# An expert search split into two groups of four, a reordered end stage and unrolled expert loops

**Profile.** One profiled execution on the slowest core, in us unless ns is written; L12 is line 12 of the kernel. 1 busy time (PEld: TensorE's weight loads), 2 busy tenths in 40 slices (PEclk: granted clock), 3 DMA queues, 4 the chain that ended last, 5 costly groups with the idle time before them and its releaser, 6 DMA issues.

```text
span 473.5 us, 5759 instructions
## 1 busy us (share of the span) xinstructions
PE 368.0 (78%) x1619; PEld 243.3 (51%) x1619; DVE 214.3 (45%) x681; ACT 146.7 (31%) x325; POOL 178.6 (38%) x280
## 2 busy tenths in 40 slices
PE   5899998879988840001369999999999999987830
PEld 3788875547776620000325647474756566552520
DVE  2555645667988767778630121213130301058220
ACT  1443323336766756000013030212112120318320
POOL 0000070003577882000360273735445362626753
PEclk9999998999999895555559999999999999998885
DMA  8834546100234334000030163423524262489531
GB/s 281 267 118 153 177 134 208 43 0 2 91 111 158 132 135 101 0 0 0 6 87 1 46 107 102 92 57 81 127 70 67 72 125 82 66 253 350 175 148 44
DMA packets 45512, 50.56 MB, mean 107 GB/s; under 512 B 8153, under 2 KB 38450, under 8 KB 45490
## 3 DMA queue, kind: packets, MB, share of 16 engines
q1 hardware_dynamic: 39538, 40.21, 26.0%
q0 software_dynamic: 5952, 10.10, 11.0%
HBM read 32.86 MB, written 17.43 MB: 106 GB/s over the span
## 4 chain that ended last, share of the span: by engine, by line
PE 59%; DVE 14%; POOL 10%; issue 6%; DMA 6%; ACT 2%; SPq 1%; POOLq 0%; DVEq 0%; ACTq 0%
PE ps L755 15%; PE ps L734 14%; PE ps L586 6%; PE ps L594 6%; PE ps L570 5%; DVE junk L959 4%; PE ps L708 3%; PE ps L670 3%; PE ps L657 3%; POOL rstd L1248 2%; DMA h_all<-ysum 2%; DMA out<-h_all 1%; POOL out L1352 1%; PE ps L721 1%; SPq L533 1%
## 5 line engine op out<-in xcount | busy, mean ns | idle before, releaser
L755 PE MATMUL ps<-wdn_s,ht_all 128*128 128x256 f32 (+1 forms) x384 | 97.1, 400 | 3.5 <-ACT ht_all L1190 2.0
L734 PE MATMUL ps<-xgt,wup_s 128*128 128x512 f32 (+1 forms) x192 | 90.1, 623 | 3.8 <-ACT ht_all L1190 2.5
L755 PEld LDWEIGHTS ps<-wdn_s,ht_all 128*128 128x128 f32 (+1 forms) x384 | 68.9, 192 | 30.0 <-issue 18.7
L1190 ACT ACTIVATE ht_all<-ps,bup_s 128x512 f32<-128x512 f32 (+1 forms) x48 | 32.9, 686 | 119.5 <-PE ps L734 119.3
L1292 POOL DMA_INDIRECT xg<-table,idx x32 | 34.1, 1066 | 92.0 <-DVE idx L1034 67.1
L1300 POOL DMA_INDIRECT ysum<-yb,idx_add x24 | 48.1, 2005 | 52.5 <-DVE idx_add L1050 39.1
L734 PEld LDWEIGHTS ps<-xgt,wup_s 128*128 128x128 f32 (+1 forms) x192 | 34.3, 186 | 55.1 <-issue 47.6
L1059 DVE TENSOR_SCALAR yb<-ps,gate 128x256 f32<-128x256 f32 x24 | 11.6, 484 | 62.8 <-PE ps L755 62.8
L570 PE MATMUL ps<-wqkv_s,heads 128*128 128x264 f32 x128 | 33.4, 409 | 7.1 <-DMA heads<-xt 5.2
L670 PE MATMUL ps<-wp_s,turned 128*128 128x264 f32 x128 | 35.1, 398 | 0.0
L570 PEld LDWEIGHTS ps<-wqkv_s,heads 128*128 128x128 f32 x128 | 25.8, 203 | 12.0 <-issue 7.4
(11 more groups left out here) (166 smaller groups left out, 508.9 us busy)
## 6 DMA issues: line engine op xcount, KB each, us to landing
wdn_s<-wdn SPq DMA_DIRECT2D x8, 640.0 KB
heads<-xt SPq DMA_DIRECT2D x8, 512.0 KB, 3.7
h_all<-x SPq DMA_DIRECT2D x8, 512.0 KB, 5.5
ht_all<-xtq SPq DMA_DIRECT2D x8, 512.0 KB, 3.6
table<-x SPq DMA_DIRECT2D x32, 128.0 KB, 1.7
ysum<-x SPq DMA_DIRECT2D x32, 128.0 KB, 1.8
h_all<-ysum SPq DMA_DIRECT2D x8, 512.0 KB, 8.1
out<-h_all SPq DMA_DIRECT2D x8, 512.0 KB, 6.1
```

The source lines that it names most:

```text
L734: mm = pe.matmul(ps[0:width, f % 2, :], wup_s[:, c, f * P:f * P + width], xgt[:, c, :], start=(c == 0), stop=(c == C - 1))
L755: mm = pe.matmul(ps[:, bank, 0:D], mid[0:rows_, f, j * P:(j + 1) * P], wdn_s[0:rows_, f, :], start=(f == 0), stop=(f == FT - 1))
L1190: act.activation(mid[0:width, f, :], ps[0:width, f % 2, :], ACT.Silu, bias=bup_s[0:width, bass.ds(g, 1), f:f + 1].rearrange("p a f -> p (a ...
```

**Old kernel.**

| | before |
|---|---|
| median of 3 runs | 472.81 us (472.04 to 473.58) |
| profiled execution, its own time | 475.33 us |
| its span in the profile | 473.5 us |
| PE busy | 368.0 us (78%) |
| DVE busy | 214.3 us (45%) |
| ACT busy | 146.7 us (31%) |
| POOL busy | 178.6 us (38%) |

**Computes.**

```python
x = layernorm(x + attention_block(x))           # x1, (4096, 256), f32
Sm = softmax(x1 @ Wr + br, axis=-1)             # (4096, 8)
G_t, idx_t = top_k(Sm.T, 512)                   # each expert picks its 512 tokens
tokens = x1[idx]                                # (512, 8, 256)
mid = silu(einsum('keh,ehf->kef', tokens, W_up[group]) + b_up[group])   # f = 682, two experts share W_up
out = einsum('kef,efh->keh', mid, W_down) + b_down
y = zeros.at[idx].add(G[..., None] * out)
return layernorm(x1 + y, axis=-1)
```

**Change tried.** The probabilities are kept as two groups of four experts, each turned to 128 partitions x 128 values. Experts 0 to 3 are searched first, on the high 14 bits as whole numbers and then on a key made of the low 16; VectorE counts two candidates, ScalarE the third by a sum of signs, and the next candidates come from the number of candidates kept. Experts 4 to 7 are searched in ten rounds of three bits, which are put between the steps of the first experts: two rounds ahead of expert 0, four in expert 0, four in expert 1, the choice in expert 2. Row numbers and gates have a buffer for each expert. In the end stage the block loads no longer wait for the gathered rows of expert 6, experts 6 and 7 use four PSUM banks, part of the factors moves from GpSimd to VectorE, expert 7's rows are normalised in two pairs on VectorE, and the loops over experts are unrolled. The table of positions `iotas` is made by GpSimd in the first stage. The declarations of buffers and semaphores are left out below.

```diff
+    sign = [1.0] * (CAND + 1) + [-1.0]
+    steps = sign + [KSEL - 0.5] * (CAND - 1) + [2.0 * KSEL - N - 1.0]
+    for base, bits in ((0, BITS - 16), (1, 16)):
+        for r in range(bits // RB + 1):
+            step = 1 << (bits - RB * (r + 1)) if r < bits // RB else 0
+            start = base if r == 0 else 0
+            steps += [step * g for g in sign]
+            steps += [start + step * q for q in range(CAND + 1)] + [0.5 - start - step * CAND]
...
+        def down_bank(e, j):
+
+            return (4, 5, 2, 3)[j] if e >= LATE else 4 + j % 2
...
             sp.wait_ge(s_ybfree, LATE + 2)
-            sp.wait_ge(s_gat[1], 16 * KT * G)
-            sp.wait_ge(s_ylate, 16 * KT)
             for b in range(NB):
                 tiles = slice(b * TB, (b + 1) * TB)
                 sp.dma_start(h_all[:, tiles, 0:D], ysum_t[:, tiles, :]).then_inc(s_yin[b], 16)
...
+                pe.wait_ge(s_prob, h + 1)
+                pe.transpose(ps[:, 7 * h, 0:P], prob[:, h].rearrange("p s e -> p (s e)"), ident).then_inc(s_svmm, 1)
+            for r in range(ROUNDS):
+                pe.wait_ge(s_cnt, r + 1)
+                pe.wait_ge(s_sign, r + 1)
+                pe.matmul(ps[:, 1, 0:CAND], same[:], cnt[:], start=True, stop=True).then_inc(s_tot, 1)
+
...
+            def count_second(r):
+
+                pe.wait_ge(s_cnt2, r + 1)
+                pe.matmul(ps[:, 7, 0:CAND2], same[:], cnt2[:], start=True, stop=True).then_inc(s_tot2, 1)
...
+                    if e < 2 and f in (3, FT - 1):
+                        count_second(2 + 4 * e + f // 4)
+                    if e == 2 and f == 1:
+                        totals_of(1)
+                    if e == 2 and f == 3:
+                        places_of(1)
+                if e + 2 < E and e != 2:
...
                 pe.wait_ge(s_wdn, 32 * e + 32)
                 for j in range(KT):
+                    bank = down_bank(e, j)
                     if last:
-                        bank = (4, 5, 2, 3)[j]
+                        pe.wait_ge(s_y, LATE * KT + (j + 3))
+                    elif e < LATE or j < 2:
+
+                        pe.wait_ge(s_y, e * KT + (j + 1))
                     else:
-                        bank = 4 + j % 2
-                    if not last or j < 2:
-
-                        pe.wait_ge(s_y, e * KT + (j + 1))
+
+                        pe.wait_ge(s_xt, C * E)
...
+                    if e < 2 and j % 2:
+                        count_second(4 + 4 * e + j // 2)
+                    if e == 2 and j == 0:
+                        lists(4)
...
+            for r in range(2):
+                count_second(r)
+            turn(0)
             lists(1)
-            turn(0, 0, True)
...
+            def count(r, values, at):
+                for q in range(CAND - 1):
+                    last = dve.tensor_scalar(junk[:, q, :], values, at[:, 1 + q:2 + q], 0.0, ALU.is_ge, ALU.add,
                                              accum_out=cnt[:, q:q + 1])
                 last.then_inc(s_cnt, 1)
+
+            def step_on(r, line, at):
+                now = S_ROUND + 2 * LANES * line
+                dve.scalar_tensor_tensor(out=ahead[:], in0=stp[:, S_SIGN:S_SIGN + LANES], scalar=at[:, 0:1],
+                                         in1=stp[:, now + 3 * LANES:now + 4 * LANES], op0=ALU.mult, op1=ALU.add).then_inc(s_ahead, 1)
                 dve.wait_ge(s_tot, r + 1)
-                dve.scalar_tensor_tensor(out=thr[:, 1:1 + CAND], in0=ps[:, 1, 0:CAND], scalar=KSEL - 0.5,
-                                         in1=cand[:].bitcast(F32), op0=ALU.is_ge, op1=ALU.mult).then_inc(s_kept, 1)
-                dve.wait_ge(s_kept, r + 1)
-                dve.tensor_reduce(thr[:, 0:1], thr[:], AX.X, ALU.max).then_inc(s_thr, 1)
-
-
+                dve.scalar_tensor_tensor(out=kept[:], in0=ps[:, 1, 0:CAND], scalar=1.0, in1=stp[:, S_LIMIT:S_LIMIT + CAND],
+                                         op0=ALU.mult, op1=ALU.is_ge, accum_out=level[:]).then_inc(s_level, 1)
+                dve.wait_ge(s_ahead, r + 1)
+                dve.wait_ge(s_level, r + 1)
+                dve.scalar_tensor_tensor(out=cand[:], in0=stp[:, now:now + LANES], scalar=level[:, 0:1], in1=ahead[:],
+                                         op0=ALU.mult, op1=ALU.add).then_inc(s_cand, 1)
+                dve.wait_ge(s_cand, r + 1)
+
+            def start_of(line):
+                now = S_ROUND + 2 * LANES * line + LANES
+                return stp[:, now:now + LANES]
...
+                at = cand[:] if r else start_of(0)
+                count(r, high, at)
+                if r == 0:
+                    dve.tensor_scalar(low_i, bits, 65535, None, ALU.bitwise_and).then_inc(s_low, 1)
+                if r == 1:
+                    dve.wait_ge(s_low, 1)
+                    dve.tensor_scalar(low, low_i, 1.0, None, ALU.add).then_inc(s_low, 1)
+                step_on(r, r, at)
+
+            dve.tensor_scalar(over, high, cand[:, 0:1], ABOVE, ALU.is_gt, ALU.mult).then_inc(s_key_low, 1)
+            dve.wait_ge(s_low, 2)
+            dve.scalar_tensor_tensor(out=low_key, in0=high, scalar=cand[:, 0:1], in1=low,
+                                     op0=ALU.is_equal, op1=ALU.mult).then_inc(s_key_low, 1)
+            dve.wait_ge(s_key_low, 2)
+            dve.tensor_tensor(low_key, low_key, over, ALU.add).then_inc(s_key_low, 1)
+            dve.wait_ge(s_key_low, 3)
+
+            for r in range(HIGH, ROUNDS):
+                at = cand[:] if r > HIGH else start_of(HIGH + 1)
+                count(r, low_key, at)
+                step_on(r, r + 1, at)
+
...
+            def guess(r):
+
+                dve.wait_ge(s_thr2, r + 1)
+                at = S_STEP2 + r * CAND2
+                dve.tensor_tensor(cand2[:], thr2[:, 0:1].bitcast(I32).to_broadcast([P, CAND2]), stp[:, at:at + CAND2].bitcast(I32),
+                                  ALU.bitwise_or).then_inc(s_cand2, 1)
+                dve.wait_ge(s_cand2, r + 1)
+                for q in range(CAND2):
+                    last = dve.tensor_scalar(junk2[:, q, :], sv2[:], cand2[:, q:q + 1].bitcast(F32), 0.0, ALU.is_ge, ALU.add,
+                                             accum_out=cnt2[:, q:q + 1])
+                last.then_inc(s_cnt2, 1)
+
...
+            def expert(e):
+                if e == 2:
+                    dve.wait_ge(s_thr2, ROUNDS2 + 1)
+                    choose(1, sv2[:], thr2[:, 0:1])
+                    gates(e + 1)
+                    spread(e + 2)
+                else:
+                    spread(e + 2)
+                    if e < 2:
+                        for r in range(2 + 4 * e, 4 + 4 * e):
+                            guess(r)
+                            settle(r)
+                    numbers(e + 2)
+                    gates(e + 1)
                 dve.wait_ge(s_ybfree, e + 2)
                 for j in range(KT):
+                    if e < 2 and j % 2:
+                        guess(4 + 4 * e + j // 2)
                     dve.wait_ge(s_dmm, KT * e + (j + 1))
-                    dve.tensor_scalar(yb[:, j, :], ps[:, 4 + j % 2, 0:D], gate[:, k, j:j + 1], None, ALU.mult).then_inc(s_y, 1)
+                    dve.tensor_scalar(yb[:, j, :], ps[:, 4 + j % 2, 0:D], gate[:, e, j:j + 1], None, ALU.mult).then_inc(s_y, 1)
+                    if e == 2 and j == 0:
+                        numbers(e + 2)
+                    if e < 2 and j % 2:
+                        settle(4 + 4 * e + j // 2)
             dve.sem_inc(s_y, 2)
             dve.wait_ge(s_iotas, 1)
             spread(0)
-            numbers(0, 0)
+            numbers(0)
+            dve.wait_ge(s_svmm, 2)
+            dve.tensor_copy(sv2[:], ps[:, 7, 0:P]).then_inc(s_sv2, 1)
+            dve.wait_ge(s_sv2, 1)
+            for r in range(2):
+                guess(r)
+                settle(r)
             spread(1)
-            numbers(1, 1)
-            gates(0, 0, 0, True)
-            with dve.Fori(0, G - 1) as g:
-                for k in range(GS):
-                    expert(g, k)
+            gates(0)
+            numbers(1)
+            for e in range(LATE):
+                expert(e)
...
                     dve.bn_aggr(fmv[:, first + t, :], fst[:, t, :]).then_inc(s_fmv, 1)
+                dve.wait_ge(s_fmv, first + count)
+                dve.tensor_scalar(fve[:, at], fmv[:, at, 1], EPS, None, ALU.add).then_inc(s_fve, count)
+                dve.tensor_scalar(fneg[:, at], fmv[:, at, 0], -1.0, None, ALU.mult).then_inc(s_fneg, count)
...
+            for b in range(3):
+                block_moments(b)
             dve.wait_ge(s_add, 16 * KT * LATE)
             dve.wait_ge(s_ylate, 16 * KT)
-            late_sum(LATE, 0, yb)
-            for j in range(1, KT):
+            for j in range(KT):
                 late_sum(LATE, j, yb)
-                block_moments(j - 1)
-            block_moments(KT - 1)
-
-            for b in range(KT, NB):
+                if j % 2 == 0:
+                    block_moments(3 + j // 2)
```

(115 more changed lines are left out.)

340 lines of the change are left out of this document (161 added, 179 removed).

**Outcome.** Run time went down by 4.1%.

The changed kernel takes 453.34 us (median of 4 runs, 451.76 to 454.65) against 472.97 us before (4 runs, 472.04 to 473.58). The ratio is 0.9585, 95% interval 0.9549 to 0.9622: 4.2% faster, 19.6 us. The profiled execution took 453.92 us, its span is 452.0 us; the one of before took 475.33 us with a span of 473.5 us. So the two traces are 21.5 us apart, 2 us more than the medians.

The account below looks back on a forecast made before the run. Two stages were taken to bound the changed part: the search, paced by VectorE's chain while TensorE waits, and the end. 10 - 1 + 1.3 - 1.5 + 9 = about 18 us, so 472.8 becomes 455 us, 80% range 447 to 463.

Parts of the forecast that it names:

- The round of the first search: First search: two counts on half the elements, one small operation fewer; 1.45 to 1.6 us a round, 15 rounds save about 10 us.
- Choice and slots: Choice and slot operations after the search: on half the elements they save about 1.3 us.
- The second search ahead of the first expert counted as zero: Ahead of expert 0: two rounds take about 5.5 us of VectorE, but gathers and transposes ran there anyway, so 0.
- 1.5 us on TensorE for the small matmuls of the hidden rounds and the second choice: Experts 0 to 2: eight rounds and second choice use VectorE's idle time; TensorE pays perhaps 1.5 us for their small matmuls.
- The end stage at 9 us: End of the kernel: earlier loads, freer ScalarE and four banks, with the last scatters still serial, counted as 9 us gained.
- The early loads: End stage: bulk loads no longer wait for the gathered rows, so they start some 7 us earlier.
- ScalarE, forecast to be free earlier: End stage: ScalarE, whose normalised rows held up the last expert's first matmuls by 2.46 us, is free earlier.
- The last down product: End of TensorE's work: the last down product should end near 444 us instead of 454.0.
- four banks take out the 1.5 us wait: End stage: four banks remove TensorE's 1.5 us wait.
- The last scatters were forecast to stay serial: Kernel's end: stores move by 8 to 10 us, but last scatters stay serial behind them and new VectorE-GpSimd exchanges.
- The way to slower that had been named: TensorE stands about 2 us at each of eight inserted counts, shared DMA engines cancel the end's gain: about 478 us; slower 0.03.

**Why the prediction was right in its sum, and which of its steps missed.**

The kernel went from 472.97 to 453.34 us, and 455 us had been forecast with a range of 447 to 463. The main cause is in two separate stretches. Between the copy of the probabilities and the first up product the trace lost 13.7 us (58.3 to 44.6 us), because the chain there has only four experts to search, with the other four searched under the experts' matmuls; and the end stage lost 8.8 us (73.8 to 65.0 us from expert 5's addition to the end), because the bulk loads start behind the last addition and four banks let TensorE run on. With all rounds of the second search put ahead of expert 0 the kernel took 475.91 us, as much as the kernel before within the noise (ratio 1.0015, 0.9986 to 1.0044), so in the search the hiding is what pays. No run took the unrolled loops, the separate buffers or the positions made by GpSimd apart; experts 3 to 5 took 25.3 us each on both sides.

- **The round of the first search: right, a little better.** It had been forecast that two counts on half the elements take about 0.65 us and that one small operation leaves the chain, for a round of 1.45 to 1.6 us. It took 1.44 us, of which the counts 0.63. The whole stretch lost 11.1 us where 9 had been forecast, low keys included (these took 0.9 us of VectorE). With the third candidate counted on VectorE too, the kernel took 458.25 us, a ratio to before of 0.9661 instead of 0.9585, and the round 1.71 us: ScalarE's share is 0.27 us of a round, about 4 of the 11 us.
- **Choice and slots (the operations that give each chosen token its place): right in kind.** 1.3 us had been forecast from the half length, and 2.0 us were measured (6.9 to 4.9 us).
- **The second search ahead of the first expert counted as zero: right as a sum, but it was not free.** It had been forecast that its two rounds cost nothing, as gathers and transposes ran there anyway. From the first row numbers to the first up product it was 11.9 us before (231.63 to 243.53) and 11.0 after (218.03 to 229.03). The gathers did get faster: the first one took 1.22 us instead of 3.10 us, as it no longer met the wide comparison, and expert 0's tokens were ready 9.1 us behind the row numbers instead of 11.7. But the up product began 1.9 us after that (229.03 against 227.13), because the lists of expert 1 go first on TensorE and their comparison stood on VectorE behind the two rounds. The gain of the gathers paid for that delay.
- **1.5 us on TensorE for the small matmuls of the hidden rounds and the second choice: near the 1.6 us by which the stretch of the experts grew, but for another reason.** Expert 0 grew by 0.5 us (28.0 to 28.5) and expert 1 by 0.1 us (25.36 to 25.44), so the eight counts cost 0.6 us at most. Expert 2 took 27.2 instead of 25.4 us, because the granted clock fell to 0.55 and 0.60 for some 4 us; where it stayed at 1.00, in two kernels with the same order of work up to there, expert 2 took 25.6 us. So the hidden rounds and the second choice cost about 0.8 us, and the clock of that execution 1.6 us. Of these together 0.2 us came back in experts 3 to 5, and 0.6 us because expert 5's addition began 0.9 us behind its last product instead of 1.4.
- **The end stage at 9 us: right in its sum, measured 8.8.** The early loads were named first, and without them nearly all of it is gone: with their two waits put back the kernel took 461.77 us (ratio 0.9739), and the end stage 73.2 us, nearly the 73.8 of before. ScalarE, forecast to be free earlier, no longer held up TensorE, which had stood 2.46 us for it in expert 7's up product. The last down product was forecast to end 10 us earlier; counted from expert 5's addition it ended 45.1 us behind it instead of 54.3, 9.2 us earlier. The waits that the forecast named make only 4 of these. A third one, 1.96 us for ScalarE inside the last down product, went too, and TensorE's granted clock, which had been 0.81 and 0.85 behind the last two waits, was 1.00 in both products of expert 7: its up product took 10.69 us, where the last two thirds of it alone had taken 8.96.
- **The failed step: "four banks take out the 1.5 us wait".** This sized the banks by the wait of the kernel before, and not by the wait that the change itself makes. The early loads share the DMA engines with the gathered rows of expert 6: the last of these took 5.82 us to land, before 2.74 us. With their two waits put back, which starts the loads behind the gathers, it was 2.72 us. With two banks TensorE stands until the rows are there: put back to two, it stood 4.29 us, its granted clock was then 0.71, so that it reached expert 7 6.7 us later, and the kernel took 458.89 us (ratio 0.9702), 1.2% over the changed one. So the banks are worth 6.6 us of the end stage in the traces, and not 1.5. And the early loads alone, put into the kernel before, made it slower, 477.71 against 474.22 us (ratio 1.0085). The terms do not add: the loads cost 0.85% alone and give 1.5% with the banks and with three blocks of moments in front of the sums.
- **The last scatters were forecast to stay serial: right.** First to last of the eight took 12.3 us before and 12.2 us after. The factors in pairs did not shorten this: the second pair's sums stand on VectorE behind the first pair's normalising, which waits 2.88 us for GpSimd.
- **The way to slower that had been named** (TensorE stands at each inserted count, and shared DMA engines eat the end's gain, 478 us) did not come. (Its own terms, eight waits of 2 us and 9 us at the end on top of 455, make 480.) A count on TensorE cost 0.1 us or less on the average, and not 2. The second half is real: it is what happened when the early loads were put into the kernel before alone.

The Trainium skill, in "DMA: Bandwidth & Descriptors", section "Issuing engines are not separate DMA queues", says that transfers begun by any engine interleave on the same 16 DMA engines. The traces agree: the landing of GpSimd's gather went from 2.74 to 5.82 us when SyncE's loads ran beside it, and to 5.62 us in the kernel before with only its two waits taken away.

**What to carry to other kernels.**

A serial search that only part of the later work needs can be cut so that the first consumers wait for their own part alone, and the rest rides in the idle time of the engine that does it; what that is worth is the full length of the rounds hidden (8 x 2.84 us here), and it is paid in small matmuls that cost TensorE about 0.1 us each or less. When a transfer is started earlier, ask at once which other transfer it will now delay and who waits for that one: an early load without the buffers that bridge the delay can be slower than the late load. Size a wait as it will be after the change, not as the trace of before has it, and count TensorE's clock behind it: here a wait of 4.29 us made TensorE 6.7 us late.

**What the runs showed of the hardware.**

An indirect DMA whose issue on GpSimd meets VectorE's wide comparison (128x4096, bf16) takes GpSimd about as much longer as the comparison has left. The timeline of the kernel before (start, us, engine, line):

```profile
242.39 0.98 POOL L1292 DMA_INDIRECT xg<-table,idx  x1 [0.30 <-PE ps L721]
242.66 2.29 DVE L1027 TENSOR_TENSOR ht_all<-part_f,heads 128x4096 bf16<-128x4096 bf16 x1
243.67 2.10 POOL L1292 DMA_INDIRECT xg<-table,idx  x1 [0.30 <-issue]
...
272.77 2.28 DVE L1027 TENSOR_TENSOR ht_all<-part_f,heads 128x4096 bf16<-128x4096 bf16 x1
272.93 3.64 POOL L1300 DMA_INDIRECT ysum<-yb,idx_add  x1 [8.10 <-DVE idx_add L1050]
276.87 1.55 POOL L1300 DMA_INDIRECT ysum<-yb,idx_add  x1 [0.30 <-issue]
```

A gather takes 0.95 us where it runs alone, and 2.10 us where the comparison ends 1.3 us into it; an addition takes 3.64 instead of 1.55 us when it starts with one. Only the issue that starts beside the comparison pays; the gather at 242.39, which had begun 0.27 us before it, took 0.98 us. The second search's counts, which run on VectorE beside the gathers in the changed kernel, do not do this (1.22 and 0.96 us). The Trainium skill, in "SBUF — State Buffer", section "Who interferes with whom", has it that a VectorE tensor_tensor with both inputs in SBUF contends only with GpSimd's reads and did not stall a DMA issued by GpSimd. Here such an operation and such a DMA did meet, and the issue became up to 2 us longer; the measurement decides for this shape.

TensorE's granted clock differs between executions of the same instructions. Behind a 2 us list of bf16 matmuls with 8 columns it fell to 0.55 and 0.60 in the changed kernel (levels of 1.2 and 2.4 GHz mixed) and stayed at 1.00 in two other traces with the same order; by the length of the 36 matmuls behind it, it fell in three of five. The first 16 up matmuls, with the clock still rising, took 8.61 us with two banks for expert 6 and 10.09 us in the changed kernel, though the two programs are the same up to there. Both together are over 3 us of a single trace, which is why the profiled spans here are a poor measure of effects under 1%. What makes the clock fall in one execution and not in the next stays open.
